# A two-stage graph network on one core: the first network's output transposed by its last product, paired input transposes, and the nodes' own features added on the diagonal of the edge counts

**Trace summary.** The page is one execution under the profiler, slowest core; times in us unless marked ns, Lnnn a source line. Parts: engine busy times, 40 slices in busy tenths (PEclk is TensorE's granted clock), DMA queues, the critical chain, the costliest instruction groups (busy, mean ns, idle before and its releaser), DMA issues.

```text
span 968.7 us, 25302 instructions
## 1 busy us (share of the span) xinstructions
PE 895.8 (92%) x11374; PEld 741.3 (77%) x11374; DVE 712.8 (74%) x691; ACT 497.3 (51%) x522; POOL 302.5 (31%) x205
## 2 busy tenths in 40 slices
PE   0588999999999969999999999999999989999995
PEld 0368898998989969647778888888888867777774
DVE  6878999999999977485666655655565666777672
ACT  2654556555545534253344344444434357777772
POOL 5674674838380810499950000000000000000000
PEclk9998999999999989999999999999999989999998
DMA  3024344443444424304433343443342357777761
GB/s 108 17 80 145 98 131 142 150 141 114 130 132 137 138 71 135 130 1 131 117 111 118 115 133 114 133 122 110 120 125 76 110 172 229 225 238 251 246 205 38
DMA packets 81375, 126.84 MB, mean 131 GB/s; under 512 B 9808, under 2 KB 58064, under 8 KB 81136
## 3 DMA queue, kind: packets, MB, share of 16 engines
q1 hardware_dynamic: 78128, 121.98, 40.5%
q0 software_dynamic: 3136, 3.22, 1.4%
HBM read 84.22 MB, written 40.94 MB: 129 GB/s over the span
## 4 chain that ended last, share of the span: by engine, by line
PE 55%; DVE 2%; issue 1%; ACT 0%; DVEq 0%
PE net_ps_hi L1085 14%; PE net_ps_hi L1068 14%; PE net_ps_lo L1068 14%; PE net_ps_m L1021 6%; PE net_ps_ft L1021 3%; PE net_ps_hi L1021 1%; PE net_ps_m L1120 1%; PE net_ps_t L1115 1%; DVE net_wide L719 1%; PE net_ps_lo L1051 0%; ACT net_wide L949 0%; PE net_ps_t L1029 0%; PE net_ps_ft L1029 0%; DVE net_first L803 0%; DVE net_high L801 0%
## 5 line engine op out<-in xcount | busy, mean ns | idle before, releaser
L949 ACT ACTIVATE net_wide<-net_raw 128x3584 fp32r<-128x3584 uint8 (+1 forms) x78 | 235.8, 3023 | 44.3 <-PE net_ps_hi L1085 28.0
L719 DVE CAST net_wide<-net_raw 128x3584 fp32r<-128x3584 uint8 (+1 forms) x103 | 200.4, 1952 | 75.2 <-PE net_ps_lo L1068 54.9
L1068 PE MATMUL net_ps_hi<-net_wide,net_first 128*128 128x512 f32 (+1 forms) x637 | 249.1, 395 | 1.6 <-DVE net_first L804 1.6
L1068 PE MATMUL net_ps_lo<-net_wide,net_first 128*128 128x512 f32 (+1 forms) x637 | 241.5, 383 | 0.0
L457 ACT ACTIVATE build_cnts<-build_ps_cnt 128x980 uint16<-128x980 f32 (+4 forms) x176 | 153.8, 902 | 164.4 <-PE build_ps_cnt L547 160.6
L339 DVE TENSOR_TENSOR build_hot_lo<-build_grid_lo,build_keys_t 128x4096 bf16<-128x4096 bf16 x100 | 224.5, 2282 | 0.0
L566 PE MATMUL build_ps_out<-build_parts_pad,build_cnts 128*128 128x195 bf16 x2401 | 222.1, 249 | 0.0
L566 PEld LDWEIGHTS build_ps_out<-build_parts_pad,build_cnts 128*128 128x128 fp8e4 x2401 | 203.0, 98 | 3.6 <-issue 0.2
L1085 PE MATMUL net_ps_hi<-net_wide,net_second 128*128 128x512 f32 (+1 forms) x637 | 158.0, 401 | 2.9 <-DVE net_second L881 2.4
L252 POOL DMA_INDIRECT build_edges<-in_edges,build_start_i x49 | 120.1, 2451 | 103.5 <-DVE build_start_i L323 75.0
L1085 PEld LDWEIGHTS net_ps_hi<-net_wide,net_second 128*128 128x128 f32 x637 | 116.5, 192 | 39.5 <-ACT net_wide L949 9.8
(11 more groups left out here) (153 smaller groups left out, 668.9 us busy)
## 6 DMA issues: line engine op xcount, KB each, us to landing
net_raw<-edge_counts SPq DMA_DIRECT2D x168, 448.0 KB, 3.6
edge_counts<-build_cnts SPq DMA_DIRECT2D x168, 224.0 KB
xres<-in_x SPq DMA_DIRECT2D x1, 1568.0 KB, 6.9
net_raw<-edge_counts SPq DMA_DIRECT2D x14, 112.0 KB, 2.0
out<-xres SPq DMA_DIRECT2D x12, 128.0 KB, 4.2
build_rows<-in_dst_rows,build_row_i POOLq DMA_INDIRECT x49, 3.2
build_edges<-in_edges,build_start_i POOLq DMA_INDIRECT x49, 2.5
edge_counts<-build_cnts SPq DMA_DIRECT2D x7, 112.0 KB
```

Of the source, the lines that this page charges most:

```text
L719: return issue(expanded[e % WIDE_RING][:, 0:n, :, :].rearrange("p w a d -> p (w a d)"), raw[e % RAW_RING][:, 0:n, :, :].rearrange("p w a d ...
L949: expand(act, lambda to, x: nc.scalar.activation(to, x, ACT.Identity), e).then_inc(grown["act"], 1)
L1068: last = nc.tensor.matmul(ps[(b + 1) % 2][:, 0:n * P], first[:, c, lo:lo + H], expanded[e % WIDE_RING][:, 0:n, k, :], start=(c == 0), stop ...
```

**Timings so far.**

| | us |
|---|---|
| median of 3 runs | 970.44 (970.21 to 971.12) |
| the profiled execution's own time | 970.53 |
| its span | 968.7 |
| build, until the last total | 395.6 |
| first network, first transpose to first matmul of the second sum | 396.4 to 437.8 |
| TensorE's granted clock, 396 to 437 us | 1.00 |
| TensorE's granted clock, 437 to 445 us | 0.79 |

**Task.**

```python
def _gin_conv(x, src, dst, Wa, ba, Wb, bb):
    agg = jax.ops.segment_sum(x[src], dst, num_segments=N)
    h = x + agg
    h = jax.nn.relu(h @ Wa + ba)
    return h @ Wb + bb

h = jnp.maximum(_layernorm(x, axis=-1), 0.0)
h = jax.nn.relu(_gin_conv(h, src, dst, W1, b1, W2, b2))      # 64 -> 128 -> 128
x = x + _gin_conv(h, src, dst, W3, b3, W4, b4)               # 128 -> 128 -> 64
h = jnp.maximum(_layernorm(x, axis=-1), 0.0)
...   # messages mlp3(h), segment_sum over the edges, mlp3 of [h, sums], added to x
```

**Patch.**

- The build keeps one more column in each part of the features, and a window's check column comes first for even windows and last for odd ones, so that the features of a pair of windows lie side by side.
- The first network transposes two windows at once into 128 rows. Its first layer is two products, one on each half of the rows, with W1 on both halves of the partitions, into two banks. Its second layer takes the hidden values as the stationary operand, so that the nodes come out as rows and no transpose back follows. ScalarE copies the transposed input and applies the first bias and the ReLU to both banks in one instruction; VectorE adds the second bias and cuts the low bits off; ScalarE's ReLU writes the high part; VectorE forms the low part.
- The node's own features are no longer added after the second sum. GpSimd adds an identity to the diagonal tiles of the widened counts, and TensorE waits for it at the pieces that hold one.
- GpSimd's tallies are spread: four after the first block's diagonal, two after the second's, one after the third's. The comparison of the tallies moves from piece 20 to piece 24, and the use of its result by one block.

```diff
@@ -30,7 +30,8 @@
 NU = -(-NW // 2)
 NA = NW + NW % 2
 FX = F + 1
-FXP = 196
+FT = F + 2
+FXP = 3 * FT
 TAG = 8192
 SMALLEST = 2.0 ** -9
...
@@ -119,7 +120,8 @@
         h64 = sums[:, :, 0:F]
         xin = xres[:, :, :]
         parts_pad = sb("parts_pad", [P, NW, FXP], BF16)
-        parts64 = parts_pad[:, :, 0:3 * FX].rearrange("p w (t f) -> p w t f", f=FX)
+        parts66 = parts_pad[:, :, :].rearrange("p w (t f) -> p w t f", f=FT)
+        parts64 = parts66[:, :, :, 1:F + 1]
 
         ramp = sb("ramp", [P, P])
...
@@ -256,10 +258,11 @@
                 pool.wait_ge(rows_known, 1)
                 gather_rows(0, *SPANS[0])
                 gather_rows(1, *SPANS[1])
+                gather_edges(0, *SPANS[0])
                 pool.wait_ge(tags, 3)
                 for t in range(2):
-                    nc.gpsimd.tensor_scalar(parts64[:, :, t, F], tag_parts[:, t, :], 1 / SMALLEST, None, ALU.mult).then_inc(tags, 1)
-                gather_edges(0, *SPANS[0])
+                    nc.gpsimd.tensor_scalar(parts66[:, :, t, 0:FT:F + 1], tag_parts[:, t, :, None].broadcast_to([P, NW, 2]), 1 / SMALLEST,
+                                            None, ALU.mult).then_inc(tags, 1)
                 half = SPANS[2][0] + STEP
                 gather_rows(2, SPANS[2][0], half, early=True)
                 gather_edges(1, *SPANS[1])
...
@@ -554,7 +558,8 @@
 
                     for t in range(lo, hi):
                         w, c = 2 * u + t // (NW + 1), t % (NW + 1)
-                        to = ps_out[u % 2][:, w % 2, 0:3 * FX]
+                        to = ps_out[u % 2][:, w % 2, 0:3 * FX].rearrange("p (t f) -> p t f", f=FX)
+                        with_check = slice(w % 2, w % 2 + FX)
                         if t == 0:
                             pe.wait_ge(copied, base(u + 1))
                             if u == 0:
@@ -564,9 +569,9 @@
                                 pe.wait_ge(totalled, u - 1)
                         if c < NW:
                             last = nc.tensor.matmul(to, cnts[u % A_RING][:, w % 2, c, :],
-                                                    parts_pad[:, c, 0:3 * FX], start=(c == 0), stop=False)
+                                                    parts66[:, c, :, with_check], start=(c == 0), stop=False)
                         else:
-                            last = nc.tensor.matmul(to, small_b[:, :], parts_pad[:, w, 0:3 * FX],
+                            last = nc.tensor.matmul(to, small_b[:, :], parts66[:, w, :, with_check],
                                                     start=False, stop=True)
                         if c == NW:
                             last.then_inc(summed_out, 1)
...
 
+TALLIES = {0: (0, 1, 2, 3), 1: (4, 5), 2: (6,)}
...
@@ -668,18 +676,21 @@
 
         ps_hi = [ph.ps(f"ps_hi{i}", [P, 512]) for i in range(2)]
         ps_lo = [ph.ps(f"ps_lo{i}", [P, 512]) for i in range(2)]
-        ps_m = ph.ps("ps_m", [P, 512])
-        ps_t = ph.ps("ps_t", [P, 512])
+        ps_mt = ph.ps("ps_mt", [P, 2, 512])
+        ps_m, ps_t = ps_mt[:, 0, :], ps_mt[:, 1, :]
         ps_ft = ph.ps("ps_ft", [P, 512])
+        ps_check = ph.ps("ps_check", [P, 512])
         ps_f = ps_ft[:, 0:4 * F].rearrange("p (w f) -> p w f", f=F)
-        ps_in = (ps_t, ps_ft)
-        ps_check = ph.ps("ps_check", [P, 2])
+        ps_mid = (ps_hi[0], ps_lo[0])
+        ps_in = (ps_ft, ps_check)
 
...
@@ -709,6 +719,30 @@
         def nb(e):
             b = (e // PIECES) % BLOCKS
             return min(4, NW - 4 * b)
+
+        def halves(b):
+
+            n = windows(b).stop - windows(b).start
+            return n - n // 2, n // 2
+
+        def features_of(w, rows):
+
+            return flat_sums[:, w * FX + 1:w * FX + 1 + rows]
+
+        def half(b):
+            return slice(2 * P * (b % 2), 2 * P * (b % 2 + 1))
+
+        def slot(b, j):
+
+            at = (j % 2) * halves(b)[0] + j // 2
+            return slice(at * P, (at + 1) * P)
+
+        def own_tiles(e):
+
+            b, i = e // PIECES, e % PIECES
+            return [(j, (4 * b + j) % PIECE) for j in range(nb(e)) if (4 * b + j) // PIECE == i]
+
+        own_pieces = [e for e in pieces(0) if own_tiles(e)]
 
         def expand(eng, issue, e):
 
...
 
-                expand(pool, nc.gpsimd.tensor_copy, 0).then_inc(grown["pool"], 1)
-                for i in range(PIECES):
+                def add_own(b):
+
+                    for e in pieces(0)[b * PIECES:(b + 1) * PIECES]:
+                        if e not in own_pieces:
+                            continue
+                        engine, count = EXPAND[e]
+                        pool.wait_ge(grown[engine], count)
+                        for j, k in own_tiles(e):
+                            tile = expanded[e % WIDE_RING][:, j, k, :]
+                            last = nc.gpsimd.tensor_tensor(tile, tile, ident[:, :], ALU.add)
+                        last.then_inc(own_added, 1)
+
+                def tally_keys(i):
                     w = slice(i * PIECE, (i + 1) * PIECE)
                     inside, source = tagged[:, 0, :, :], tagged[:, 1, :, :]
                     nc.gpsimd.tensor_scalar(inside, keys[:, 1, w, :], float(NW), None, ALU.is_lt)
@@ -769,6 +814,12 @@
                     nc.gpsimd.tensor_tensor(tally[:, 0:2, w], tagged[:, :, :, 0], tagged[:, :, :, 1], ALU.add).then_inc(tallied, 1)
                     pool.wait_ge(tallied, i + 1)
 
+                expand(pool, nc.gpsimd.tensor_copy, 0).then_inc(grown["pool"], 1)
+                for b in range(BLOCKS):
+                    add_own(b)
+                    for i in TALLIES.get(b, ()):
+                        tally_keys(i)
+
             @block.vector
             def _(dve):
                 v = nc.vector
...
 
-                def copy0(b):
-                    n = (windows(b).stop - windows(b).start) * P
-                    dve.wait_ge(turned, b + 1)
-                    if b:
-                        dve.wait_ge(product_a, b)
-                    v.tensor_copy(xT[0:F, 0:n], ps_in[b % 2][0:F, 0:n]).then_inc(xt_ready, 1)
+                def bias0(b):
+                    n = windows(b).stop - windows(b).start
+                    dve.wait_ge(product_b, b + 1)
+                    if b >= 2:
+                        dve.wait_ge(split_done, b - 1)
+                    v.tensor_tensor(biased[b % 2][:, 0:n, :], ps_mid[b % 2][:, 0:n * P].rearrange("p (w f) -> p w f", f=H),
+                                    Bc["L0_gnn_b2r"][:, None, :].broadcast_to([P, n, H]), ALU.add).then_inc(biased_ready, 1)
+                    dve.wait_ge(biased_ready, b + 1)
+                    if b >= 2:
+                        dve.wait_ge(high_done, b - 1)
+                    v.tensor_scalar(cut[b % 2][:, 0:n, :].bitcast(I32), biased[b % 2][:, 0:n, :].bitcast(I32), -4096, None,
+                                    ALU.bitwise_and).then_inc(cut_ready, 1)
 
                 def split0(b):
                     w = windows(b)
                     n = w.stop - w.start
-                    ps = ps_lo[b % 2][:, 0:n * P].rearrange("p (w f) -> p w f", f=P)
-                    dve.wait_ge(back_out, b + 1)
-                    if b:
-                        dve.wait_ge(split_done, b)
-                    v.tensor_scalar(high[:, 0:n, :], ps.bitcast(I32), -4096, None, ALU.bitwise_and).then_inc(high_ready, 1)
-                    dve.wait_ge(high_ready, b + 1)
-                    v.tensor_copy(first[:, w, 0:H], high_f[:, 0:n, :])
-                    v.tensor_tensor(first[:, w, H:2 * H], ps, high_f[:, 0:n, :], ALU.subtract).then_inc(split_done, 1)
-
-                for s in range(BLOCKS + 3):
+                    dve.wait_ge(high_done, b + 1)
+                    v.scalar_tensor_tensor(first[:, w, H:2 * H], biased[b % 2][:, 0:n, :], 0.0, first[:, w, 0:H].bitcast(FP32),
+                                           ALU.max, ALU.subtract).then_inc(split_done, 1)
+
+                for s in range(BLOCKS + 1):
                     if s < BLOCKS:
-                        copy0(s)
-                    if 0 <= s - 3:
-                        split0(s - 3)
+                        bias0(s)
+                    if s:
+                        split0(s - 1)
 
                 def stage1(b, i):
                     if 0 <= b < BLOCKS:
...
-                            v.tensor_tensor(xT[:, 0:n * P], ps_hi[(b + 1) % 2][:, 0:n * P], hT[:, columns(b)], ALU.add).then_inc(x_half, 1)
+                            v.tensor_copy(xT[:, 0:n * P], ps_lo[(b + 1) % 2][:, 0:n * P]).then_inc(x_half, 1)
                             dve.wait_ge(x_half, b + 1)
-                            v.tensor_tensor(xT[:, 0:n * P], xT[:, 0:n * P], ps_lo[(b + 1) % 2][:, 0:n * P], ALU.add).then_inc(x_ready, 1)
+                            v.tensor_tensor(xT[:, 0:n * P], xT[:, 0:n * P], ps_hi[(b + 1) % 2][:, 0:n * P], ALU.add).then_inc(x_ready, 1)
                         if i == 1:
                             dve.wait_ge(out4, b + 1)
...
```

(177 more changed lines are left out.)

**After the run.** Run time went up by 0.67%.

The changed kernel takes 976.17 us (median of 9 runs, 974.41 to 980.85) against 970.33 us (10 runs, 969.11 to 971.59): ratio 1.0067, 95% interval 1.0052 to 1.0082, that is 5.8 us slower. A faster kernel was forecast.

The account below looks back on a forecast made before the run. TensorE was taken to set the pace, then to stall at piece 7 for GpSimd's add behind four tallies. 970.4 - 4.9 (piece 7 earlier) - 1.3 (old idle time) + 2.0 (clock) + 0.5 (piece 15) = 966.7 us, range 959.5 to 972.5.

Parts of the forecast that it names:

- Two terms of its sum: Second sum's piece 7 beginning 4.9 us earlier than before, and the build, for which the sum held no term.
- The network's speed: First network: 2.1 to 2.3 us a block instead of 2.98, the second sum starting near 425 us, some 12 us earlier.
- When the add is done: GpSimd free at 402.9 us, then four tiles, four tallies (46.1 us), casts (4.5 us), piece 7's tiles: near 457 us.
- When TensorE wants it: In the second sum, TensorE would want piece 7 at 449 us; before the change it had it at 461.9 us.
- the idle time at piece 7: TensorE's stall in the second sum, from wanting piece 7 at 449 us until its add near 457 us.
- Behind piece 7: Later second sum: 1.3 us won from old idle time, about 2 us lost to the clock, about 0.5 us at piece 15.
- The rival: Diagonal adds behind VectorE's casts, 1.2 us late in each of twelve second-sum blocks: 14 us, about 981 us; slower 0.19.

**Why the prediction was wrong.**

The prediction named the mechanism that decided the outcome, an add to diagonal tiles queued on GpSimd behind four tallies, and still forecast 966.7 us where 976.2 were measured. Two terms of its sum failed. It let the first piece of the second block of the second sum ("piece 7") begin 4.9 us earlier than before, and it began 3.6 us later, because the add was put 8.5 us too early. And it put the build, whose layout the change also touches, at nothing, where it costs 4.7 us by itself; 2.4 us of that show in the trace of the changed kernel and are part of the 8.5.

**Main cause.** In the changed kernel TensorE waits 7.7 us at piece 7 for GpSimd's add to the diagonal tiles, and runs at a granted clock of 0.54 for the 6 us behind it. With all seven tallies moved behind the adds of the first three blocks, and the comparison that needs them moved along, the kernel took 965.3 us instead of 976.2: the place of the tallies is worth 10.8 us, and in that version the change is 0.59% faster than the kernel before instead of 0.67% slower. With one tally more ahead of the add it took 988.6 us, 12.4 us more, and the wait grew from 7.7 to 20.8 us. The 10.8 us are not the wait alone. The two traces, 11.8 us apart, show what they are made of (a read-out is VectorE's first instruction on the sums of a block): 10.4 us are saved between the first and the second read-out, by the wait and the slow clock behind it; 2.3 us between the start of the second sum and its first read-out; and 5.7 us in the first network, where GpSimd no longer works beside VectorE. Against that, later blocks lose 4.2 us, and the build, with the same code, happened to end 2.1 us later.

**Second cause, missed.** The prediction left the build out of its sum. The changed build reads each moving operand as three runs of 65 columns instead of 195 in a row, which takes 1.8 ns more on each of 2450 matmuls (a window's columns then also lie 198 apart instead of 196, which was not tried by itself). The build's part of the change, put alone into the kernel before, made it 0.48% slower (0.32 to 0.65), 4.7 us; three runs alone 0.39% (0.22 to 0.57), 3.8 us; an odd start alone 0.06% (-0.08 to 0.19). The price stood in no row of the kernel before. What stood there was how full the build is from 100 to 300 us: TensorE 48.5 to 48.8 us of each 50, VectorE 49.7 to 49.9. By these rows the few us might have been hidden behind VectorE; they were not: VectorE waited 3.4 us more in the build, mostly for keys that come from TensorE. A term with a range was to be put there, not nothing.

**The network's speed.** Forecast: 2.1 to 2.3 us a block, the second sum beginning near 425 us. It began at 429.8 us: 2.4 us of that from the build, the rest because VectorE was sized at 2.0 us a block and needed 2.5 (0.69 + 0.70 + 1.13). In the second half of the network VectorE is busy for 12.7 of 13.5 us and sets the pace. The forecast priced all three of its instructions near the 0.65 to 0.69 us of the old ones, the subtraction from two SBUF operands too. Beside GpSimd's tallies that one takes 1127 ns, without them 707, while the bias add, with one operand in PSUM, takes 0.69 us either way. The Trainium skill, page "SBUF — State Buffer", section "Who interferes with whom", says that a VectorE instruction with two SBUF inputs contends with a GpSimd instruction that reads SBUF. These numbers agree. (The 41.4 us that the prediction counts from the build's end run from the first transpose; from the build's last total they were 42.2. Nothing hung on it.)

**When the add is done.** Forecast 457 us, measured 465.5. The 8.5 us are 2.7 from GpSimd's later start (free at 405.6 instead of 402.9; 2.4 of them are the build's), 0.4 from the four first tiles (2.44 instead of about 2), and 5.4 from the tallies: 56.0 us for four instead of 50.6. The tallies had been priced at 11.5 us beside the old network; beside the new one they took 12.8 and 12.3, and 15.1 and 15.8 beside the second sum. The old duration did not carry over. The change gave VectorE more work on SBUF operands in that very stretch, which would explain it; this was not tested.

**When TensorE wants it.** Forecast 449 us, measured 457.4. Besides the later start of the second sum, a 2.0 us wait for ScalarE to widen piece 1, and two stretches at a granted clock of 0.67 and 0.59, lengthened the seven pieces ahead of piece 7 from 24.1 to 27.6 us. These cost nothing in the end, as the add came later still. So the idle time at piece 7, 8 us by the forecast and about as long in the trace, was right by luck: both of its ends lay about 8.5 us later than forecast, for reasons that are only in part the same.

**Behind piece 7.** Forecast: 1.3 us won, as TensorE's old idle time around the first read-out falls into the stall, which it did; 2 us given back to the clock; 0.5 us lost at the add for piece 15 (the second piece of the third block): together 1.2 us lost. Measured: 3.0 us lost from the start of piece 7 to the end of the second sum. Behind piece 7's wait the granted clock was 0.54 for 6.1 us, about 2.8 us lost (6.1 times 0.46, an estimate): the mechanism was right and its size near. At piece 15 TensorE did not wait for the add; instead it waited 1.1 us for VectorE's split of the normalized features, which took 1.05 us beside a tally where it otherwise takes 0.69.

**The rival.** The prediction's way to a slower kernel was adds coming 1.2 us late in each of twelve blocks, 14 us. That is not what happened: with the tallies moved back, TensorE waited 0.4 us in all for diagonal adds. From the first read-out to the last matmul of the second sum that kernel still needs 311.9 us, where the kernel before needs 307.4. The loss lies in the four blocks from the fifth read-out to the ninth, which take 111.4 us beside four tallies, 106.9 in the kernel before, and 106.7 in the changed kernel, where the adds run there without tallies. So it goes with the tallies, and the adds alone cost nothing there.

**What the change is worth.** Near its start the network did as intended: TensorE's block went from 2.98 to 1.94 us, and the stage from 42.2 to 31.8 us beside the tallies, 26.1 us without. Against the kernel before, the version with the tallies moved back is 0.59% faster (0.37 to 0.81), with the build's loss still in it. A version that also reads the operands in one run wasn't tried.

**What to carry to other kernels.**

When work is moved to an idle engine, its place in that engine's queue is what counts: sum up everything ahead of it, with durations taken beside the neighbours that it will have after the change, and compare with when the consumer wants it; here the kernel with four tallies ahead took 10.8 us longer than the one with one per block, from the third on, where that wait was gone. A change of layout in an earlier stage is part of the change: where a stage is full, multiply even 2 ns by the number of matmuls. Work that is only put off still runs beside something: four of the seven late tallies cost about 1.2 us each. After a critical stage has been shortened, look again at what had been hidden under it.

**What the runs showed of the hardware.**

- A matmul of 195 bf16 columns that reads its moving operand in three runs of 65 takes about 1.8 ns more than one that reads them in a row (49 in 4.42 us instead of 4.33; the windows' pitch was 198 columns instead of 196 as well). A start at an odd bf16 element, in a row, changed the time of the kernel by 0.06% (-0.08 to 0.19).
- Two fp32 products of 256 columns, one on each half of the rows and into two banks, took 0.64 us together, where one of 512 columns on one half took 1.05 us.
- VectorE's subtraction of two SBUF operands of 512 fp32 columns took 1127 ns on average beside GpSimd's tallies and 707 without them; the add of a PSUM operand took 0.69 us either way.
- A short wait of TensorE was often followed by a lower clock, but not always: after the 2.0 us wait that ended at 436.9 us the granted clock was 0.59 over the next 4.2 us, and after the 7.7 us wait that ended at 465.5 us it was 0.54 over 6.1 us; in the kernel with two tallies ahead a wait of 2.2 us for ScalarE, ending at 437.7 us, left it at 1.00 from 434 to 442 us. What makes the difference was not tested.
